# A residual input copied to the output early, with the dense results added to it by DMA

## The chip, the cores and the metric

One core of a Trainium2 chip runs the whole kernel. The metric is device microseconds for one execution. The time of the kernel before is the median of 3 runs.

## The reference

```python
h = jnp.maximum(_layernorm(x, axis=-1), 0.0)          # x: 100000 x 128, fp32
h = h @ W_in2f
Wij = (ssp(f_ij @ W_f1 + b_f1) @ W_f2 + b_f2) * rcut_ij[:, None]   # 25000 edges, 20 features
x_ij = h[idx_j] * Wij
agg = jax.ops.segment_sum(x_ij, idx_i, num_segments=n_atoms)
return x + (ssp(agg @ W_o1 + b_o1) @ W_o2 + b_o2)     # ssp(t) = softplus(t) - log 2
```

A graph layer: a message for each of 25,000 edges, summed into its target node, then a small dense network over all 100,000 nodes whose result is added to x. Messages matter to few nodes, but every node passes through the dense part and needs its own row of x.

## The kernel before

**Messages.** Edges are worked in 49 chunks of 512 (four tiles of 128). GpSimd first issues 196 indirect DMAs that gather the rows of x (L513). PE, ACT and DVE work out the messages chunk by chunk, already multiplied by W_o1, and leave them in rows_io. GpSimd then issues 196 scatters (L525): indirect DMAs that add 128 rows of 512 bytes each to agg in DRAM. Four semaphores, scattered[j], keep them in order: a scatter of tile j of a chunk waits until that of tile j of the chunk before has landed. Meanwhile the queue of SP clears agg (L356), asks for source indices of each chunk (next_src, L349) and for features of the later chunks (load_feats, L382). next_src waits on DVE's progress, six chunks back.

**Dense part.** The 100,000 nodes are cut into 98 blocks of 1024 rows (512 KB, 128 partitions of 4096 bytes); each block is two halves. For a half, PE transposes the aggregate (L826), ACT does exp and ln (L648, L653), DVE a min and max (L1156), PE the product with W_o2 (L690), and DVE adds the product to x in SBUF (add_rows, L1166), in place. SP loads aggregates (load_agg, L412) into seven slots, so at most seven blocks run ahead of PE. It loads x (load_x, L409) into XSLOTS = 37 slots and stores the finished blocks to out (store, L434). The first 37 blocks of x are loaded as soon as their slots are free of message data; the other LATE = 61 are loaded into a slot once its block has been stored (refill, paced by refills), and stores are held back by up to HELD blocks in the second half. FLIGHTS = 20 semaphores take turns over the loads and stores of x. The bias b_o2 is added by PE for the first EARLY = 12 blocks and by GpSimd for the others, in place in the x slot (L536), after its last scatter. Blocks 0 to 11 need aggregates of low nodes only and start before all scatters are done; block 12 and the following ones wait for agg_done, which GpSimd raises when the last scatter has landed.

Of the kernel before, what the change touches and what calls it, by code (L numbers as in the profile page):

```python
# [9 lines left out]
ALU = mybir.AluOpType  # L10
ACT = mybir.ActivationFunctionType

P = 128
NODES = 100000
EDGES = 25000
D = 128
# [8 lines left out]
TPC = 4  # L25
CHUNK = TPC * P
CHUNKS = -(-EDGES // CHUNK)
TILES = CHUNKS * TPC
GROUP = 7
# [14 lines left out]
ROWS = 1024  # L44
RPP = ROWS // P
BLOCK = RPP * D
BLOCKS = -(-NODES // ROWS)
HALVES = 2 * BLOCKS
ASLOTS = 7
# [6 lines left out]
EARLY = LOW_BLOCKS - 2  # L56
FIELDS = RBF + 3
PAY = 80
FBUFS = 4
FLIGHTS = 20  # L60
SCRATCH = 30

XROWS = CHUNKS // 2
# [3 lines left out]
XSLOTS = XROWS + XEDGE + XWORK + XSPARE  # L67
XFIRST = 16
LATE = BLOCKS - XSLOTS
EAGER = 14  # L70
HELD = 6
RING = 4
BACK = 3
BGROUP = 2 * ASLOTS
# [8 lines left out]
def gnn_layer(nc, x, src, dst, edge_attr, edge_weight, w_in2f, w_f1, b_f1, w_f2, b_f2, w_o1, b_o1, w_o2, b_o2, out):  # L83
# [4 lines left out]
    with ExitStack() as ctx:  # L88

        def sb(name, shape, dt=F32):  # L90
            return ctx.enter_context(nc.sbuf_tensor(name, shape, dt))
# [4 lines left out]
        def sem(name):  # L96
            return ctx.enter_context(nc.semaphore(name))
# [84 lines left out]
        x_sb = x_rows[0:XFIRST] + x_more + x_rows[XFIRST:]  # L182
# [16 lines left out]
        bo2_rows = sb("bo2_rows", [P, D])  # L199
# [22 lines left out]
        ps_z2, ps_o = bank[0:RING], bank[RING:7] + [ps_mask]  # L222
# [37 lines left out]
        src_in = [sem(f"src_in{c}") for c in range(GROUP)]  # L260
        x_in = [sem(f"x_in{k}") for k in range(FLIGHTS)]
        agg_in = [sem(f"agg_in{k}") for k in range(ASLOTS)]
        stored = [sem(f"stored{k}") for k in range(FLIGHTS)]

        bn_done = sem("bn_done")
        ln_step = sem("ln_step")
# [30 lines left out]
        o_ps = sem("o_ps")  # L297
        added = sem("added")
# [8 lines left out]
        def block_rows(ap, m):  # L307
            at = min(m * ROWS, NODES - ROWS) if isinstance(m, int) else m * ROWS
            return ap[bass.ds(at, ROWS), :].rearrange("(p r) d -> p (r d)", p=P)
# [8 lines left out]
        def _(sp):  # L318
# [60 lines left out]
            def load_feats(n):  # L379
                quarter, first = divmod(TPC * (n - NATURAL), PART)  # L380
                sp.wait_ge(fT_sb, max(NATURAL, n - FBUFS + 1))
                sp.dma_start(  # L382
                    feat_in_rows[n % FBUFS].rearrange("w (j c) -> w j c", c=P),
                    paid[first : first + TPC, :, quarter * P : (quarter + 1) * P].rearrange("j w c -> w j c"),
                ).then_inc(feat_in_dma[n % FBUFS], 16)
# [8 lines left out]
            for n in range(2 * GROUP, 4 * GROUP):  # L394
                next_src(n)
                first = PACED * GROUP + (n - 2 * GROUP) * CLEARS
                for zb in range(first, min(first + CLEARS, ZBLOCKS)):
                    clear(zb)
            sp.wait_ge(s_moved, 16)
            for n in range(4 * GROUP, CHUNKS):  # L400
                next_src(n)
                if n > NATURAL:
                    load_feats(n - 1)
            load_feats(CHUNKS - 1)

            def load_x(m, k):
                if m >= FLIGHTS:
                    sp.wait_ge(x_in[m % FLIGHTS], 16 * (m // FLIGHTS))
                sp.dma_start(x_sb[k], block_rows(x, m)).then_inc(x_in[m % FLIGHTS], 16)  # L409

# [16 lines left out]
            rows_left = list(range(XFIRST + len(x_more), XSLOTS))  # L427

            def store(m):
                new = (max(0, m * ROWS - (NODES - ROWS))) // RPP  # L430
                sp.wait_ge(added, 2 * m + 2)
                if m >= FLIGHTS:
                    sp.wait_ge(stored[m % FLIGHTS], 16 * (m // FLIGHTS))
                sp.dma_start(block_rows(out, m)[new:P, :], x_sb[m % XSLOTS][new:P, :]).then_inc(stored[m % FLIGHTS], 16)  # L434

            def refills(m):
                eager = max(0, min(m, EAGER) - 3)
                return min(LATE, eager + max(0, m - EAGER) * (LATE - EAGER + 3) // (XSLOTS + LATE - EAGER - 14))

            late, sent, asked = 0, 0, ASLOTS  # L440

            def refill(upto):
                nonlocal late
                while late < upto:
                    sp.wait_ge(stored[late % FLIGHTS], 16 * (late // FLIGHTS + 1))
                    load_x(late + XSLOTS, late % XSLOTS)
                    late += 1

            def more_agg(upto):
                nonlocal asked  # L450
# [12 lines left out]
            for m in range(EARLY):  # L463
                more_agg(min(m + ASLOTS + 1, LOW_BLOCKS))
                store(m)
                sent += 1
                refill(refills(m))
                if m % 2:
                    load_x_over_rows(rows_left[0], rows_left[0] - len(x_more))
                    rows_left.pop(0)  # L470
# [3 lines left out]
            sp.wait_ge(agg_done, 1)  # L474
            for m in range(EARLY, BLOCKS):
                more_agg(m + ASLOTS + 1)
                while sent <= m - min(HELD, max(0, m - BLOCKS // 2) // 6):
                    store(sent)
                    sent += 1
                refill(refills(m))  # L480
            assert late == LATE
            for m in range(sent, BLOCKS):
                store(m)
            for k in range(FLIGHTS):
                sp.wait_ge(stored[k], 16 * ((BLOCKS - 1 - k) // FLIGHTS + 1))

        @block.gpsimd
        def _(gp):  # L490
            gp.memset(ident[:, :], 0.0).then_inc(s_ident, 1)
            gp.memset(pair_mask, 0.0).then_inc(s_ident, 1)
            gp.memset(ident_bf[:, :], 0.0).then_inc(s_ident, 1)
            gp.wait_ge(s_ident, 3)
            gp.affine_select(out=ident_bf[:, :], in_=ident_bf[:, :], compare_op=ALU.not_equal, fill=1.0, base=0, pattern=[[-1, P]], channel_multiplier=1).then_inc(s_ident, 1)
            gp.affine_select(out=ident[:, :], in_=ident[:, :], compare_op=ALU.not_equal, fill=1.0, base=0, pattern=[[-1, P]], channel_multiplier=1).then_inc(s_ident, 1)

            gp.affine_select(out=pair_mask, in_=pair_mask, compare_op=ALU.is_ge, fill=1.0, base=-1, pattern=[[-1, CHUNK]], channel_multiplier=1).then_inc(s_ident, 1)
            gp.iota(dump_i, pattern=[[P, TPC]], base=DUMP, channel_multiplier=1).then_inc(s_iota, 1)
            gp.memset(ones_bf[:, :], 1.0).then_inc(s_iota, 1)  # L500
            gp.iota(lin_i, pattern=[[P, TPC]], base=0, channel_multiplier=1).then_inc(s_iota, 1)
            gp.iota(iota_i, pattern=[[1, CHUNK]], base=0, channel_multiplier=0).then_inc(s_iota, 1)

            gp.wait_ge(s_prep, 2)
            for t in range(TILES):
                chunk = t // TPC
                c = chunk % GROUP
                if t == SCRATCH * TPC:
                    gp.wait_ge(cols_set, 1)
                    gp.wait_ge(s_moved, 16)  # L510
                if t % TPC == 0 and chunk >= GROUP:
                    gp.wait_ge(gathered[c], 16 * TPC * (chunk // GROUP))
                gp.indirect_dma_start(  # L513
                    rows_io[:, t * D : (t + 1) * D], None, x[:, :], bass.IndirectOffsetOnAxis(dst_idx[:, t : t + 1], 0)
                ).then_inc(gathered[c], 16)

            gp.wait_ge(s_zero, 16 * (ZBLOCKS + 1))
            for t in range(TILES):
                chunk, j = divmod(t, TPC)
                if j == 0:  # L520
                    gp.wait_ge(msgs_ready, chunk + 1)
                    gp.wait_ge(rows_set, chunk + 1)
                if chunk:
                    gp.wait_ge(scattered[j], 16 * chunk)
                gp.indirect_dma_start(  # L525
                    agg[:, :], bass.IndirectOffsetOnAxis(agg_idx[:, t : t + 1], 0), rows_io[:, t * D : (t + 1) * D], None, compute_op=ALU.add
                ).then_inc(scattered[j], 16)
            for j in range(TPC):
                gp.wait_ge(scattered[j], 16 * CHUNKS)
            gp.sem_inc(agg_done, 1)  # L530


            for m in range(EARLY, BLOCKS):
                gp.wait_ge(x_in[m % FLIGHTS], 16 * (m // FLIGHTS + 1))
                rows = x_sb[m % XSLOTS].rearrange("p (r d) -> p r d", d=D)
                gp.tensor_tensor(rows, rows, bo2_rows[:, :].rearrange("p (a d) -> p a d", a=1).to_broadcast([P, RPP, D]), ALU.add).then_inc(biased, 1)  # L536


        @block.scalar
# [312 lines left out]
        def _(dve):  # L852
# [304 lines left out]

            def add_rows(b):
                m, k = divmod(b, 2)
                if k == 0 and m < EARLY:  # L1160
                    dve.wait_ge(x_in[m], 16)
                elif k == 0:
                    dve.wait_ge(biased, m - EARLY + 1)
                dve.wait_ge(o_ps, b + 1)
                rows = x_sb[m % XSLOTS][:, k * CHUNK : (k + 1) * CHUNK]
                dve.tensor_tensor(rows, ps_o[b % RING][:, :], rows, ALU.add).then_inc(added, 1)  # L1166
# [32 lines left out]
```

## Time and profile before

| | |
|---|---|
| median of 3 runs | 944.41 us (943.9 to 945.1) |
| the profiled execution's own time | 941.95 us |
| its span, first to last instruction | 940.1 us |
| busy: PE, PE weight loads, DVE, ACT, GpSimd | 77%, 67%, 68%, 55%, 75% |
| DMA | 250.56 MB, mean 267 GB/s |
| mean granted TensorE clock | 0.927 of full speed |

The page gives an average over stages with different limits, so it has to be read by stage: in its line of 40 slices a slice is 23.5 us, and a digit is the busy share in tenths. A packet is what a DMA engine moves in one piece; each DMA ends with a very small packet on each of the 16 engines, which the table counts as under 512 bytes. Engine times in the trace are starts and durations in us from the start of the span.

### The profile page before, as it was taken

To read this page: it belongs to the slowest core of one execution; us is meant where nothing else is said; L and a number is where in the kernel's file an instruction comes from. 1 tells how busy PE (TensorE), PEld (TensorE's weight loads), DVE (VectorE), ACT (ScalarE), POOL (GpSimd) and SP (SyncE) were. 2 spreads that over 40 slices of the span, in tenths; PEclk is the share of its full clock that TensorE was granted. 3 is DMA by queue.
4 is the path that set the end of the run, shared out by engine and by line. 5 is a ranking of instruction groups with operands and counts; after the bars stand their busy time and mean duration, and the time that the engine had idled before them with its cause. 6 is when DMAs were issued, how large, how long until landed. Compare 5 with 4: busy or idle time off the path is not lost.

```text
span 940.1 us, 17472 instructions
## 1 busy us (share of the span) xinstructions
PE 726.0 (77%) x5277; PEld 633.7 (67%) x5331; DVE 636.7 (68%) x2043; ACT 520.8 (55%) x988; POOL 701.6 (75%) x492
## 2 busy tenths in 40 slices
PE   1344899997998998988999926912988888888885
PEld 1112788886887887876777716912977777888885
DVE  5864777776776867767866623810977777777776
ACT  0312566553554564554665505811977777878784
POOL 7777777777738888888887887678999996555540
PEclk9965999998998999998999977965999999999998
DMA  5699687786754544554559589997999999999997
GB/s 161 207 388 390 216 294 249 296 316 251 298 180 59 70 63 53 84 79 66 79 74 334 100 247 349 340 360 195 366 418 419 420 419 420 419 420 420 418 420 302
DMA packets 102003, 250.56 MB, mean 267 GB/s; under 512 B 19226, under 2 KB 48361, under 8 KB 95678
## 3 DMA queue, kind: packets, MB, share of 16 engines
q1 hardware_dynamic: 67454, 224.34, 62.2%
q0 software_dynamic: 34496, 25.72, 18.0%
q14 instruction: 44, 0.36, 0.1%
q8 instruction: 9, 0.15, 0.1%
HBM read 132.80 MB, written 117.20 MB: 266 GB/s over the span
## 4 chain that ended last, share of the span: by engine, by line
DMA 35%; PE 33%; ACT 10%; issue 8%; DVE 5%; POOL 5%; SPq 2%; ACTq 1%; DVEq 0%; POOLq 0%
DMA agg_in_sb<-agg 20%; PE bank L690 11%; DMA agg<-rows_io,agg_idx 10%; PE bank L739 5%; POOL agg L525 5%; PE bank L727 5%; DMA paid<-rows_io 4%; PE bank L677 3%; ACT work_sb L602 3%; PE bank L826 3%; ACT work_sb L576 2%; ACT work_sb L580 2%; PE bank L716 2%; PE ps_mask L690 2%; PE bank L683 1%
## 5 line engine op out<-in xcount | busy, mean ns | idle before, releaser
L525 POOL DMA_INDIRECT agg<-rows_io,agg_idx x196 | 304.6, 1554 | 85.1 <-issue 53.4
L513 POOL DMA_INDIRECT rows_io<-in_x_dram,dst_idx x196 | 193.0, 985 | 61.3 <-issue 59.4
L1156 DVE SCALAR_TENSOR_TENSOR act<-act,bank 128x512 f32<-128x512 f32 x196 | 134.8, 688 | 132.1 <-ACT act L653 127.6
L648 ACT ACTIVATE act<-bank,ln 128x512 f32<-128x512 f32 x196 | 134.9, 688 | 126.2 <-PE bank L826 122.7
L826 PE MATMUL bank<-ident,agg_in_sb 128*128 128x128 f32 x784 | 122.2, 280 | 101.5 <-DMA agg_in_sb<-agg 101.5
L826 PEld LDWEIGHTS bank<-ident,agg_in_sb 128*128 128x128 f32 x784 | 91.7, 143 | 111.0 <-issue 66.4
L690 PE MATMUL bank<-wo,act 128*128 128x128 f32 x1176 | 156.5, 276 | 1.5 <-DVE act L1156 1.2
L536 POOL TENSOR_TENSOR rows_io<-rows_io,bo_rows 128x1024 f32<-128x1024 f32 x52 | 121.9, 2400 | 44.1 <-DMA rows_io<-in_x_dram 41.9
L690 PEld LDWEIGHTS bank<-wo,act 128*128 128x128 f32 x1176 | 145.5, 193 | 1.2 <-issue 0.4
L653 ACT ACTIVATE act<-act,half 128x512 f32<-128x512 f32 x196 | 139.5, 712 | 0.0
L716 PE MATMUL bank<-work_sb 128*128 128x512 f32 (+3 forms) x392 | 118.6, 446 | 0.4 <-DVE work_sb L1015 0.4
L1015 DVE SCALAR_TENSOR_TENSOR work_sb<-bank,per_edge,work_sb 128x128 f32<-128x128 f32 x196 | 55.2, 344 | 82.1 <-PE bank L690 82.1
L716 PEld LDWEIGHTS bank<-work_sb 128*128 128x128 f32 x392 | 74.3, 196 | 50.5 <-issue 20.9
L980 DVE SCALAR_TENSOR_TENSOR work_sb<-edge_sb,per_edge,ps_mask 128x512 f32<-128x512 int32 x196 | 95.5, 543 | 1.1 <-PE bank L716 1.1
L572 ACT ACTIVATE work_sb<-bank,ln 128x512 f32<-128x512 f32 x49 | 33.7, 687 | 97.2 <-PE bank L677 67.7
L727 PE MATMUL bank<-wo,work_sb 128*128 128x128 f32 x392 | 56.8, 288 | 20.7 <-ACT work_sb L580 20.7
L739 PE MATMUL bank<-rows_io,work_sb 128*128 (+1 forms) x576 | 72.2, 275 | 0.0
L727 PEld LDWEIGHTS bank<-wo,work_sb 128*128 128x128 f32 x392 | 47.4, 191 | 32.3 <-ACT work_sb L580 32.3
L739 PEld LDWEIGHTS bank<-rows_io,work_sb 128*128 128x128 f32 x576 | 68.1, 192 | 0.0
L1166 DVE TENSOR_TENSOR rows_io<-bank,rows_io 128x512 f32<-128x512 f32 x96 | 65.7, 684 | 0.0
L595 ACT ACTIVATE rows_io<-bank 128x512 f32 (+1 forms) x49 | 29.3, 597 | 64.3 <-PE bank L739 64.3
L690 PE MATMUL bank<-w,work_sb 128*128 128x128 f32 x392 | 53.0, 279 | 15.0 <-DVE work_sb L1032 12.6
(159 smaller groups left out, 1174.9 us busy)
## 6 DMA issues: line engine op xcount, KB each, us to landing
agg<-agg_in_sb SPq DMA_DIRECT2D x49, 1024.0 KB
agg_in_sb<-agg SPq DMA_DIRECT2D x98, 512.0 KB, 15.0
rows_io<-in_x_dram SPq DMA_DIRECT2D x64, 512.0 KB, 14.6
out_dram<-rows_io SPq DMA_DIRECT2D x64, 512.0 KB, 14.3
edge_sb<-src_padded SPq DMA_DIRECT2D x49, 256.0 KB, 3.6
edge_sb<-in_x_dram SPq DMA_DIRECT2D x21, 512.0 KB, 13.5
out_dram<-edge_sb SPq DMA_DIRECT2D x20, 512.0 KB, 13.1
work_sb<-in_x_dram SPq DMA_DIRECT2D x10, 512.0 KB, 14.3
```

The lines of the kernel that those rows point to most:

```text
L513: gp.indirect_dma_start(rows_io[:, t * D : (t + 1) * D], None, x[:, :], bass.IndirectOffsetOnAxis(dst_idx[:, t : t + 1], 0)).then_inc(gath ...
L525: gp.indirect_dma_start(agg[:, :], bass.IndirectOffsetOnAxis(agg_idx[:, t : t + 1], 0), rows_io[:, t * D : (t + 1) * D], None, compute_op= ...
L536: gp.tensor_tensor(rows, rows, bo2_rows[:, :].rearrange("p (a d) -> p a d", a=1).to_broadcast([P, RPP, D]), ALU.add).then_inc(biased, 1)
L648: act.activation(act2[u % RING][:, :], ps_z2[u % RING][:, :], ACT.Exp, bias=ln2[:, :]).then_inc(exp2, 1)
L653: act.activation(tile[:, :], tile[:, :], ACT.Ln, bias=half[:, :], scale=0.5).then_inc(log2, 1)
L690: mm = pe.matmul(tile, lhs[:, j * P : (j + 1) * P], w[:, :], start=parts is None, stop=True, skip_group_check=parts is not None)
L716: mm = pe.matmul(ps_sumT[:, j * P : CHUNK], msg[:, j * D : (j + 1) * D], pairs[j][:, :], start=j == 0, stop=True, skip_group_check=True,)
L727: mm = pe.matmul(ps_sum[:, j * D : (j + 1) * D], sumT[:, j * P : (j + 1) * P], wo1[:, :], start=j == 0, stop=True, skip_group_check=True,)
L739: mm = pe.matmul(ps_sum[:, to * D : (to + 1) * D], onward[i][:, to * P : (to + 1) * P], sent, start=False, stop=True, skip_group_check=True)
L826: tr = pe.transpose(ps_z2[u % RING][:, j * P : (j + 1) * P], agg_in_sb[:, slot, at : at + D], ident[:, :])
L980: op = dve.scalar_tensor_tensor(pairs[j][:, :], src_all[:, c, j * P :], src_now[:, k : k + 1], ps_mask[:, 0 : CHUNK - j * P], ALU.is_equal ...
L1156: dve.scalar_tensor_tensor(act2[k][:, :], act2[k][:, :], LOG_CAP, ps_z2[k][:, :], ALU.min, ALU.max).then_inc(act2_sb, 1)
```

## The change

- After the clears, SP's queue issues three copies from x to out, DRAM to DRAM, behind each request for source indices from the 29th chunk on, until the 61 blocks 37 to 97 are copied (copy_x). All count on one semaphore, copied.
- Loads of x for blocks 37 to 97 are gone (refill, refills, and the holding back of stores). SP stores blocks 0 to 36 plainly, each as soon as it is due.
- For blocks 37 to 97 DVE writes product plus bias into the slot, without x. GpSimd no longer adds the bias for them; it waits once for all copies, and then issues for each block a DMA that adds the slot to out in DRAM. SUMS = 8 semaphores take turns, so that eight of these are open at most.
- Before DVE writes a slot again it waits for the slot's last store or accumulating DMA, 37 blocks earlier.
- FLIGHTS goes from 20 to 14.

```diff
--- before.py
+++ after.py
@@ -57,7 +57,8 @@
 FIELDS = RBF + 3
 PAY = 80
 FBUFS = 4
-FLIGHTS = 20
+FLIGHTS = 14
+SUMS = 8
 SCRATCH = 30
 
 XROWS = CHUNKS // 2
@@ -67,8 +68,7 @@
 XSLOTS = XROWS + XEDGE + XWORK + XSPARE
 XFIRST = 16
 LATE = BLOCKS - XSLOTS
-EAGER = 14
-HELD = 6
+COPIES = 3
 RING = 4
 BACK = 3
 BGROUP = 2 * ASLOTS
@@ -261,6 +261,8 @@
         x_in = [sem(f"x_in{k}") for k in range(FLIGHTS)]
         agg_in = [sem(f"agg_in{k}") for k in range(ASLOTS)]
         stored = [sem(f"stored{k}") for k in range(FLIGHTS)]
+        copied = sem("copied")
+        summed = [sem(f"summed{k}") for k in range(SUMS)]
 
         bn_done = sem("bn_done")
         ln_step = sem("ln_step")
@@ -397,10 +399,19 @@
                 for zb in range(first, min(first + CLEARS, ZBLOCKS)):
                     clear(zb)
             sp.wait_ge(s_moved, 16)
+            def copy_x(m):
+                new = (max(0, m * ROWS - (NODES - ROWS))) // RPP
+                sp.dma_start(block_rows(out, m)[new:P, :], block_rows(x, m)[new:P, :]).then_inc(copied, 16)
+
+            to_copy = list(range(XSLOTS, BLOCKS))
+            assert COPIES * (CHUNKS - 4 * GROUP) >= LATE
             for n in range(4 * GROUP, CHUNKS):
                 next_src(n)
                 if n > NATURAL:
                     load_feats(n - 1)
+                for m in to_copy[0:COPIES]:
+                    copy_x(m)
+                to_copy = to_copy[COPIES:]
             load_feats(CHUNKS - 1)
 
             def load_x(m, k):
@@ -427,24 +438,12 @@
             rows_left = list(range(XFIRST + len(x_more), XSLOTS))
 
             def store(m):
-                new = (max(0, m * ROWS - (NODES - ROWS))) // RPP
                 sp.wait_ge(added, 2 * m + 2)
                 if m >= FLIGHTS:
                     sp.wait_ge(stored[m % FLIGHTS], 16 * (m // FLIGHTS))
-                sp.dma_start(block_rows(out, m)[new:P, :], x_sb[m % XSLOTS][new:P, :]).then_inc(stored[m % FLIGHTS], 16)
-
-            def refills(m):
-                eager = max(0, min(m, EAGER) - 3)
-                return min(LATE, eager + max(0, m - EAGER) * (LATE - EAGER + 3) // (XSLOTS + LATE - EAGER - 14))
-
-            late, sent, asked = 0, 0, ASLOTS
-
-            def refill(upto):
-                nonlocal late
-                while late < upto:
-                    sp.wait_ge(stored[late % FLIGHTS], 16 * (late // FLIGHTS + 1))
-                    load_x(late + XSLOTS, late % XSLOTS)
-                    late += 1
+                sp.dma_start(block_rows(out, m), x_sb[m]).then_inc(stored[m % FLIGHTS], 16)
+
+            asked = ASLOTS
 
             def more_agg(upto):
                 nonlocal asked
@@ -463,8 +462,6 @@
             for m in range(EARLY):
                 more_agg(min(m + ASLOTS + 1, LOW_BLOCKS))
                 store(m)
-                sent += 1
-                refill(refills(m))
                 if m % 2:
                     load_x_over_rows(rows_left[0], rows_left[0] - len(x_more))
                     rows_left.pop(0)
@@ -474,15 +471,10 @@
             sp.wait_ge(agg_done, 1)
             for m in range(EARLY, BLOCKS):
                 more_agg(m + ASLOTS + 1)
-                while sent <= m - min(HELD, max(0, m - BLOCKS // 2) // 6):
-                    store(sent)
-                    sent += 1
-                refill(refills(m))
-            assert late == LATE
-            for m in range(sent, BLOCKS):
-                store(m)
+                if m < XSLOTS:
+                    store(m)
             for k in range(FLIGHTS):
-                sp.wait_ge(stored[k], 16 * ((BLOCKS - 1 - k) // FLIGHTS + 1))
+                sp.wait_ge(stored[k], 16 * ((XSLOTS - 1 - k) // FLIGHTS + 1))
 
 
 
@@ -530,10 +522,20 @@
             gp.sem_inc(agg_done, 1)
 
 
-            for m in range(EARLY, BLOCKS):
+            for m in range(EARLY, XSLOTS):
                 gp.wait_ge(x_in[m % FLIGHTS], 16 * (m // FLIGHTS + 1))
                 rows = x_sb[m % XSLOTS].rearrange("p (r d) -> p r d", d=D)
                 gp.tensor_tensor(rows, rows, bo2_rows[:, :].rearrange("p (a d) -> p a d", a=1).to_broadcast([P, RPP, D]), ALU.add).then_inc(biased, 1)
+
+            gp.wait_ge(copied, 16 * LATE)
+            for m in range(XSLOTS, BLOCKS):
+                new = (max(0, m * ROWS - (NODES - ROWS))) // RPP
+                gp.wait_ge(added, 2 * m + 2)
+                if m >= XSLOTS + SUMS:
+                    gp.wait_ge(summed[(m - XSLOTS) % SUMS], 16 * ((m - XSLOTS) // SUMS))
+                gp.dma_start(block_rows(out, m)[new:P, :], x_sb[m % XSLOTS][new:P, :], accum_op=ALU.add).then_inc(summed[(m - XSLOTS) % SUMS], 16)
+            for k in range(SUMS):
+                gp.wait_ge(summed[k], 16 * ((LATE - 1 - k) // SUMS + 1))
 
 
         @block.scalar
@@ -1157,8 +1159,19 @@
 
             def add_rows(b):
                 m, k = divmod(b, 2)
+                if m >= XSLOTS:
+                    last_use, ring, rings = (m - XSLOTS, stored, FLIGHTS) if m < 2 * XSLOTS else (m - 2 * XSLOTS, summed, SUMS)
+                    if k == 0:
+                        dve.wait_ge(ring[last_use % rings], 16 * (last_use // rings + 1))
+                    dve.wait_ge(o_ps, b + 1)
+                    rows = x_sb[m % XSLOTS][:, k * CHUNK : (k + 1) * CHUNK].rearrange("p (r d) -> p r d", d=D)
+                    dve.tensor_tensor(
+                        rows, ps_o[b % RING][:, :].rearrange("p (r d) -> p r d", d=D),
+                        bo2_rows[:, :].rearrange("p (a d) -> p a d", a=1).to_broadcast([P, TPC, D]), ALU.add,
+                    ).then_inc(added, 1)
+                    return
                 if k == 0 and m < EARLY:
-                    dve.wait_ge(x_in[m], 16)
+                    dve.wait_ge(x_in[m % FLIGHTS], 16 * (m // FLIGHTS + 1))
                 elif k == 0:
                     dve.wait_ge(biased, m - EARLY + 1)
                 dve.wait_ge(o_ps, b + 1)
```

## Rows read from the trace of the kernel before

**Rows 1.** The page: the DMA lines of the 40 slices.
```profile
DMA  5699687786754544554559589997999999999997
GB/s 161 207 388 390 216 294 249 296 316 251 298 180 59 70 63 53 84 79 66 79 74 334 100 247 349 340 360 195 366 418 419 420 419 420 419 420 420 418 420 302
```

**Rows 2.** Busy time by stage (window, its length, busy us of each engine).
```profile
core 0: us, PE busy (x) PEld busy (x) DVE busy (x) ACT busy (x) POOL busy (x), PEclk, DMA share, GB/s
290.00:460.00 170.00, 153.73 (x1014) 128.47 (x1033) 123.72 (x560) 90.66 (x205) 142.04 (x92) 0.95 0.50 69
...
575.00:650.00 75.00, 38.25 (x318) 37.26 (x322) 33.00 (x51) 33.87 (x53) 54.93 (x37) 0.80 1.01 303
650.00:684.00 34.00, 30.46 (x256) 30.27 (x257) 25.75 (x40) 26.98 (x42) 34.00 (x15) 0.90 0.95 359
684.00:726.00 42.00, 34.76 (x299) 33.05 (x297) 31.49 (x49) 31.95 (x51) 42.00 (x19) 1.00 1.03 419
726.00:930.00 204.00, 173.76 (x1491) 166.30 (x1489) 160.71 (x251) 159.53 (x247) 124.82 (x54) 1.00 1.03 419
```

**Rows 3.** Chain of waits from 640 us: start, us, what.
```profile
649.56 3.22 DMA agg_in_sb<-agg
...
684.65 15.00 DMA agg_in_sb<-agg
...
894.61 15.77 DMA agg_in_sb<-agg
```

**Rows 4.** SP's queue in order of time: the stores of blocks 12 and 21.
```profile
659.35 0.34 SPq L434 DMA_DIRECT2D out_dram<-rows_io  x1
...
683.41 0.34 SPq L434 DMA_DIRECT2D out_dram<-edge_sb  x1
```

**Rows 5.** The scatters' line: durations in ns, idle time before them.
```profile
L525 POOL DMA_INDIRECT agg<-rows_io,agg_idx x196: 1552/1553/1624, 272.3 to 646.1; - x196
its engine sat idle before it (us, times) until:
  issue: 53.4, 174
```

**Rows 6.** GpSimd's waits from 290 to 480 us, then from 480 to 650 us.
```profile
POOL agg L525 <- DMA agg<-rows_io,agg_idx: 0.3, 1, 0.3
...
POOL agg L525 <- DMA agg<-rows_io,agg_idx: 16.2, 17, 2.0
```

**Rows 7.** SP's queue: requests for source indices, the 29th chunk's and the last.
```profile
274.85 20.85 SPq L349 DMA_DIRECT2D edge_sb<-src_padded  x3
...
491.38 0.33 SPq L349 DMA_DIRECT2D edge_sb<-src_padded  x1
```

**Rows 8.** DMA table, 700 to 750 us.
```profile
DMA packets 5752, 20.95 MB, mean 419 GB/s; under 512 B 638, under 2 KB 638, under 8 KB 5751
q1 hardware_dynamic: 5751, 20.95, 102.5%
```

**Rows 9.** GpSimd in order of time: first scatters of two chunks.
```profile
609.19 1.55 POOL L525 DMA_INDIRECT agg<-rows_io,agg_idx  x1 [1.68 <-DMA agg<-rows_io,agg_idx]
...
617.14 1.55 POOL L525 DMA_INDIRECT agg<-rows_io,agg_idx  x1 [0.82 <-DMA agg<-rows_io,agg_idx]
```

**Rows 10.** Groups of instructions: GpSimd's bias and DVE's addition.
```profile
L536 POOL TENSOR_TENSOR rows_io<-rows_io,bo_rows 128x1024 f32<-128x1024 f32 x52 | 121.9, 2400 | 44.1 <-DMA rows_io<-in_x_dram 41.9
...
L1166 DVE TENSOR_TENSOR rows_io<-bank,rows_io 128x512 f32<-128x512 f32 x96 | 65.7, 684 | 0.0
```

**Rows 11.** DMA table, 600 to 640 us: scatters beside plain transfers.
```profile
DMA packets 6393, 13.58 MB, mean 339 GB/s; under 512 B 726, under 2 KB 3420, under 8 KB 6391
...
q0 software_dynamic: 3040, 1.38, 28.2%
```

**Rows 12.** DMA table, 530 to 545 us: scatters alone.
```profile
DMA packets 1154, 0.53 MB, mean 35 GB/s; under 512 B 129, under 2 KB 1154, under 8 KB 1154
...
q0 software_dynamic: 1154, 0.53, 39.0%
```

## The prediction

> **What bounds the kernel now.** I read the page first, then the busy table by stage, the chain of waits, the waits of GpSimd, and last the DMA packets of single stretches. The page shows no engine at its limit over the whole span, but a DMA line that stays at 9 with about 420 GB/s through the last quarter [rows 1]. The stage table says the same in numbers: from 684 to 930 us the 16 DMA engines are 1.03 busy at 419 GB/s, while PE, DVE and ACT are 75 to 85% busy [rows 2]. In the chain of waits this stage is a string of aggregate loads of some 15 us each [rows 3], though such a load alone takes about 3.2 us: it stands in a queue. So the last 250 us are bound by DMA work: of the 98 blocks, each needs an aggregate load and a store of 512 KB, and 61 also a load of x.
>
> What the engines would do without that queue is seen just before: from 659.35 to 683.41 us ten blocks are handed to their stores, (683.41 − 659.35)/9 = 2.67 us apart, PE-bound [rows 4]. I use 2.66 us per block as the pace of the engines. The first of these ten is block 12, since twelve early blocks were stored before.
>
> Ahead of that, from 272 to 650 us, GpSimd sets the time: it issues 196 scatters of 1.55 us each with 0.30 us between them [rows 5]; up to 480 us it waits for practically nothing else, and from 480 to 650 us 16.2 us for its own earlier scatters to land [rows 6]. The DMA engines are only half busy there (0.50 from 290 to 460 us) [rows 2]. The profiled execution has a span of 940.1 us and a time of 941.95 us; the median of the runs shown is 944.41 us, 4.3 us over the span. I add 4.3 us to every span below. What this kernel's measurement can tell from no change is about 0.2%, 2 us.
>
> **The copies.** 61 copies of 512 KB, DRAM to DRAM, three behind each request for source indices from the 29th chunk on. In the trace these requests run from 274.85 to 491.38 us [rows 7]. At the price of a plain 4096-byte packet, worked out from the 50 us from 700: 102.5% × 16 × 50 us / (5751 − 638 = 5113) = 160 ns [rows 8], a block is 128 packets over 16 engines = 8 × 160 ns = 1.28 us, and 61 are 78 us spread over 217 us: 0.36 on top of 0.50 busy. There is room, and SP, which waits there, has time to issue them. What lies behind this cover is the scatter: each waits for the one four before it, 7.4 us earlier. Where transfers saturate the DMA engines, the scatters of a chunk start 617.14 − 609.19 = 7.95 us apart instead of 4 × 1.86 = 7.44, 0.5 us more [rows 5, 9]. Bounds of the cost: nothing, if a burst of three copies is over before the next scatters are due; and 0.5 us × 29 chunks of scatters in 217 us = 15 us, if the engines were always full. A burst is 3.8 us of a chunk's 8.6 us, nearer to nothing: I take 2 us. Without the hiding they would cost their 78 us.
>
> **What goes from the early dense blocks.** Eight eager loads of x between 585 and 620 us go, 8 × 1.28 = 10 us of DMA work, in a stretch that is 1.01 busy [rows 2]. The scatters' 16.2 us of waits shrink a little: between nothing and 16 us; most of these waits belong to loads that stay, so 2 us. This cancels the copies' 2 us, and the last scatter lands at 650 us as before.
>
> **SP, the rings, GpSimd, DVE: nothing.** FLIGHTS 20 to 14 only makes a load of x wait for one fourteen before, landed long ago. SP sends blocks 12 to 36 at once rather than held, and no refill stands ahead of an aggregate load. GpSimd loses 61 additions of 2.4 us (25 remain, 60 us from the last scatter, over by about 710 us) and gains 61 issues; even at a scatter's 1.86 us per issue that is less than a block's 2.66 us [rows 5, 10]. DVE's addition has the same shape and a PSUM source, 684 ns twice per block [rows 10]; its other operand is now the bias. If it were a tenth dearer, DVE would need 2.9 us per block and set the pace only where DMA does not. A block's x buffer is asked for again 37 blocks later, so DVE's new wait on a store (its softplus work and then PE would queue behind it) is met long before.
>
> **From block 12 to 37.** With no x loads left, DMA needs 2 × 1.28 = 2.56 us per block, less than the engines' 2.66. So block 37 is added, and the first accumulating store issued, at 659.35 + 25 × 2.66 = 726 us. By then the aggregate loads run seven or eight blocks ahead, some 45 are asked for.
>
> **From block 37 on** the removed load and store of x, 2 × 1.28 us, become one accumulating transfer that the trace does not show at this size. The nearest row is the scatter: also issued by GpSimd, also adding fp32 into DRAM, but 512 bytes to a packet. From 600 to 640 us: 28.2% × 16 × 40 us / (3420 − 726 = 2694 packets) = 67 ns each [rows 11]; where the engines are otherwise idle, 39.0% × 16 × 15 us / 1025 = 91 ns, start-up included [rows 12]. In bytes a plain packet moves 512 B in 20 ns. So an adding packet costs 47 ns more than its bytes. Lower bound for 4096 B: all 47 ns are per packet, 160 + 47 = 207 ns, 1.66 us per block. Upper bound: all is per byte, 8 × 67 = 536 ns, 4.29 us per block. My value: the destination has to be read as well before it can be written, a second pass of the same bytes, 40 of the 67 ns; the remaining 27 ns are per packet: 2 × 160 + 27 = 347 ns, 2.78 us per block. That is dearer than the 2.56 us that it replaces.
>
> This is also what the Trainium skill says (Collectives: The Full Stack, the section on the bandwidth ceiling): a reducing transfer is slower because it has two source reads on one ring, not because of the addition, and runs at about half the rate of a copy. By that alone the price would be 2 × 160 = 320 ns and the time 956 us; the scatter's 67 ns against 20 says that half the rate is not the whole of it at 512 bytes.
>
> **The sum.** After 726 us remain 98 − 45 = 53 aggregate loads, 53 × 1.28 = 68 us, and 61 × 2.78 = 170 us; the queues of SP and GpSimd share the engines, eight accumulating stores are open at once, so the engines stay full. The engines' own 61 × 2.66 = 162 us lie inside. The last landing adds 2 us: 726 + 68 + 170 + 2 = 966 us of span, 970 us in time, 2.7% slower. What was taken out of the full stage comes back as the second read, while the stretch to 726 us, which used to take x loads, runs with less to do.
>
> **Rivals.**
> *The adding is nearly free in long packets.* All the excess is per packet, 1.66 us. 68 + 101 = 169 us of DMA, just over the engines' 162: span 726 + 169 + 2 = 897, time 901 us, faster by 4.6%. For it: the packets are eight times longer, and one scatter row shows no share of bytes. Against it: bytes have to be read from DRAM. It decides below 61c = 940 − 726 − 68 − 2 = 144 us, c = 2.36 us, 295 ns a packet; between this and my value lies a continuum.
> *The adding goes byte by byte*, 536 ns: 68 + 262 = 330 us, span 1058, time 1062 us. For it: the only adding row has that rate, about 100 GB/s. Against: it leaves nothing per packet.
> *The copies hold up the scatters*: the 15 us bound, 970 + 13 = 983 us. For it: GpSimd is the bound there and waits exactly when transfers pile up [rows 6]. Against: over half of the time is free.
>
> **How the numbers follow.** Forecast (2.5 to 3.2 us per block: 953 to 995 us) 0.53; adding nearly free or at least under 2.36 us 0.27; per byte or nearly 0.10; copies hold up the scatters 0.07; something else 0.03. The range takes in the forecast, the scatter rival and the faster one down to its bound, and leaves the per-byte case out: 897 to 1010 us; the forecast's own is 953 to 995. Faster by over 0.2%: 0.27, within it 0.03, slower 0.70.
>
> **What would show it.** GpSimd's queue in the DMA table after 730 us: share × 16 × time over its 4096-byte packets gives the price, 347 ns if I am right, 207 or 536 by the rivals. The DMA line at 9 from 275 us at 0.8 to 0.9, the last scatter at 650 us within 3 us; block 37 added near 726 us; from there blocks 8 × (160 + 347) = 4.06 us apart, with PE waiting for aggregates. If blocks stay 2.7 to 2.9 us apart, or GpSimd's waits before 490 us grow by more than 5 us, I am wrong in that step.

## The result, and the profile after

The changed kernel takes 987.66 us (median of 4 runs, 986.8 to 988.29) against 944.7 us before: a ratio of 1.0455, 95% interval 1.0437 to 1.0473. It is 4.6% slower. The profiled execution has a span of 986.5 us against 940.1, 46.4 us more. I had forecast slower, 970 us; the time lies in the stated range, but 43 us were lost where I had counted 26, and not in the places where I had put them.

The table by stage of the changed kernel answers to [rows 2]:

```profile
core 0: us, PE busy (x) PEld busy (x) DVE busy (x) ACT busy (x) POOL busy (x), PEclk, DMA share, GB/s
290.00:460.00 170.00, 147.56 (x999) 122.80 (x998) 119.79 (x541) 86.53 (x196) 121.98 (x79) 0.95 0.79 202
...
575.00:650.00 75.00, 41.47 (x336) 40.22 (x336) 32.98 (x51) 35.48 (x55) 57.84 (x38) 0.80 0.94 268
650.00:684.00 34.00, 0.00 (x0) 0.00 (x0) 0.00 (x0) 0.00 (x0) 27.46 (x18) 0.50 0.51 87
684.00:726.00 42.00, 41.84 (x357) 41.84 (x358) 36.31 (x57) 37.88 (x59) 42.00 (x19) 0.94 0.96 361
726.00:930.00 204.00, 168.74 (x1449) 161.52 (x1448) 156.29 (x244) 156.42 (x242) 55.08 (x55) 1.00 1.05 297
```

From 290 to 460 us the DMA engines are 0.79 busy instead of 0.50: the copies. From 650 to 684 us, where the dense part used to run, PE, DVE and ACT do nothing at all: they wait for the last scatter. From 726 us on the DMA engines are full, 1.05 against 1.03 before, but move 297 GB/s where they moved 419. The 40 slices show the same fall against [rows 1]:

```profile
DMA  5699685985747974998997789956999999999998
GB/s 156 243 386 344 247 293 207 336 318 208 294 89 158 241 169 89 322 282 217 249 298 186 191 228 330 341 78 167 360 393 376 276 276 274 276 275 276 275 263 166
```

The scatters' line (L525 in [rows 5]) is now L517. Its first line has the times of the first and the last start:

```profile
L517 POOL DMA_INDIRECT agg<-rows_io,agg_idx x196: 1552/1553/1637, 275.1 to 677.5; - x196
...
  DMA agg<-rows_io,agg_idx: 51.9, 45
```

Before, the last scatter began at 646.1 us, now at 677.5: 31.4 us later. GpSimd waits 51.9 us for landed scatters, where it waited 16.5. From the last scatter's start to the end of the span it takes 309.0 us against 294.0. So the 46.4 us are 31.4 us ahead of the last scatter and 15.0 us behind it. Of the 31.4 us, 2.8 lie ahead of the first scatter (275.1 us against 272.3), so before any copy is issued; this first start lies between 272.3 and 276.9 us in the profiles of this case.

Most of these waits are new ones before 480 us. From 290 to 480 us GpSimd waited 0.3 us before [rows 6], and now:

```profile
POOL agg L517 <- DMA agg<-rows_io,agg_idx: 32.9, 23, 2.7
```

The prediction named more than 5 us of growth before 490 us as the sign that its step on the copies is wrong.

GpSimd in order of time from the last scatter on (start, us, and in brackets the idle time before and what ended it):

```profile
677.48 1.55 POOL L517 DMA_INDIRECT agg<-rows_io,agg_idx  x1 [0.30 <-issue]
681.00 9.29 POOL L528 TENSOR_TENSOR rows_io<-rows_io,bo_rows 128x1024 f32<-128x1024 f32 x4 [1.96 <-DMA agg<-rows_io,agg_idx]
...
758.13 0.94 POOL L536 DMA_DIRECT2D out_dram<-rows_io  x1 [18.88 <-DVE rows_io L1168]
760.48 0.88 POOL L536 DMA_DIRECT2D out_dram<-rows_io  x1 [1.41 <-DVE rows_io L1168]
...
942.08 0.85 POOL L536 DMA_DIRECT2D out_dram<-rows_io  x1 [2.95 <-DVE rows_io L1168]
945.88 0.85 POOL L536 DMA_DIRECT2D out_dram<-spare_sb  x1 [2.96 <-DVE spare_sb L1168]
```

The last scatter, the first bias addition, and then the accumulating stores. The first is issued at 758.1 us, 77 us after the additions began at 681.0; I had 726 − 650 = 76. The first ones come every 2.66 us, the later ones every 3.81 us (945.88 − 942.08 = 3.80). The waits name DVE as what GpSimd waits for, and PE in its turn waits for aggregates. What sets the pace is in the DMA table, 800 to 900 us:

```profile
DMA packets 7558, 27.53 MB, mean 275 GB/s; under 512 B 839, under 2 KB 839, under 8 KB 7556
...
q0 software_dynamic: 3777, 13.75, 68.8%
q1 hardware_dynamic: 3779, 13.76, 36.6%
```

q0 is GpSimd's queue: 68.8% × 16 × 100 us / (13.75 MB / 4096 B = 3357 packets) = 328 ns for an adding packet of 4096 bytes. q1 has the aggregate loads: 36.6% × 1600 us / 3359 = 174 ns, where plain packets took 160 on average before [rows 8]. The two queues moved as many packets each.

### The profile page after: what moved, and what is told of

Its sections match the earlier page's. It is cut to its first block, busy times and chain, and to the rows that moved or that the text cites. A ratio compares the mean times of both kernels' runs of the same rounds, so it can differ in the third digit from the quotient of the medians.

```text
span 986.5 us, 17408 instructions
## 1 busy us (share of the span) xinstructions
PE 730.7 (74%) x5331; PEld 634.5 (64%) x5331; DVE 634.8 (64%) x2043; ACT 520.2 (53%) x988; POOL 610.7 (62%) x492
## 4 chain that ended last, share of the span: by engine, by line
PE 36%; issue 23%; POOL 12%; ACT 10%; DMA 10%; DVE 4%; SPq 1%; ACTq 1%; DVEq 0%; POOLq 0%
PE bank L692 12%; POOL agg L517 7%; PE bank L741 6%; DMA agg<-rows_io,agg_idx 5%; PE bank L729 5%; POOL out_dram L536 5%; DMA paid<-rows_io 4%; ACT work_sb L604 4%; PE bank L679 3%; PE bank L828 3%; ACT work_sb L578 2%; ACT work_sb L582 2%; PE ps_mask L692 1%; PE bank L718 1%; PE bank L685 1%
## 5 line engine op out<-in xcount | busy, mean ns | idle before, releaser
L517 POOL DMA_INDIRECT agg<-rows_io,agg_idx x196 | 304.6, 1554 | 116.6 <-DMA agg<-rows_io,agg_idx 51.9
L536 POOL DMA_DIRECT2D out_dram<-rows_io x40 | 34.2, 855 | 120.0 <-DVE rows_io L1168 120.0
L604 ACT ACTIVATE work_sb<-rows_io,minus_mean 128x128 f32 (+1 forms) x196 | 62.0, 389 | 0.0
L998 DVE SCALAR_TENSOR_TENSOR work_sb<-edge_sb,last_before,bank 128x128 f32<-128x128 int32 x144 | 61.2, 474 | 0.0
```

The lines of the kernel that those rows point to most:

```text
L517: gp.indirect_dma_start(agg[:, :], bass.IndirectOffsetOnAxis(agg_idx[:, t : t + 1], 0), rows_io[:, t * D : (t + 1) * D], None, compute_op= ...
L604: op = act.activation(h[:, j * P : (j + 1) * P], rows_io[:, tile_cols(t)], ACT.Relu, bias=minus_mean[:, bass.ds(t, 1)])
```

## The experiments

The ratios are to the kernel before, run beside them on the same chip; its median was 942.54 us beside e1 to e4 and 944.58 us beside e5 to e8, so compare ratios rather than medians. This table splits each profiled span at the start of the last scatter; all values in us.

| kernel | median | ratio, 95% interval | span | last scatter at | waits for landed scatters | from there to the end |
|---|---|---|---|---|---|---|
| before | 944.7 | 1 | 940.1 | 646.1 | 16.5 | 294.0 |
| the change | 987.66 | 1.0455 [1.0437, 1.0473] | 986.5 | 677.5 | 51.9 | 309.0 |
| e1, no copies | 958.73 | 1.018 [1.0132, 1.0228] | 955.2 | 646.4 | 15.4 | 308.8 |
| e2, plain stores | 927.76 | 0.9845 [0.9805, 0.9885] | 925.0 | 676.5 | 51.3 | 248.5 |
| e3, copies in 4 KB pieces | 982.9 | 1.0435 [1.039, 1.048] | 980.7 | 671.6 | 39.8 | 309.1 |
| e4, before with copies | 974.47 | 1.0336 [1.0295, 1.0377] | 974.1 | 678.1 | 49.7 | 296.0 |
| e5, copies spread | 966.54 | 1.0251 [1.0222, 1.0279] | 964.1 | 655.2 | 22.6 | 308.9 |
| e6, adding 2 KB runs | 994.24 | 1.0525 [1.0483, 1.0568] | 992.4 | 679.0 | 51.2 | 313.4 |
| e7, before, x sooner | 941.68 | 0.9978 [0.996, 0.9996] | 939.6 | 645.2 | 14.5 | 294.4 |
| e8, e7 and four refills | 941.87 | 0.998 [0.9961, 0.9999] | 942.9 | 648.1 | 14.1 | 294.8 |

### e1: the copies left out

```diff
-                for m in to_copy[0:COPIES]:
-                    copy_x(m)
...
-            gp.wait_ge(copied, 16 * LATE)
```

> The 61 copies are left out, so 61 blocks of out hold no x; everything else is the changed kernel. Theory A (the copies hold up the scatters, and the scatters alone carry the 31 us by which the last scatter is late): the last scatter starts near 646 us again and the time falls by about 31 us, 988 to 957 us. Theory B (the scatters are late for another reason, such as the order of SP's requests or the smaller number of flights): it stays near 677 us and 988 us. By both, blocks stay 3.8 us apart once the accumulating stores set the pace.

Theory A holds. The scatters' line of this kernel:

```profile
L515 POOL DMA_INDIRECT agg<-rows_io,agg_idx x196: 1552/1554/1636, 274.0 to 646.4; - x196
...
  DMA agg<-rows_io,agg_idx: 15.4, 26
```

The last scatter starts at 646.4 us as before, and the span is 31.3 us shorter than that of the change. Behind the last scatter nothing changes (308.8 against 309.0 us). In the ratios the copies cost 2.75%, 26 us; from the first scatter to the last it takes 372.4 us here and 402.4 in the change, 30 us more.

### e2: the adding stores made plain

```diff
-... x_sb[m % XSLOTS][new:P, :], accum_op=ALU.add).then_inc(summed...
+... x_sb[m % XSLOTS][new:P, :]).then_inc(summed...
```

> The accumulating stores become plain stores of the same tiles from the same queue of GpSimd, so 61 blocks of out hold no x; the copies stay. If the second read of the adding packets (327 ns against some 160) is what makes blocks 3.81 us apart, the pace falls to the engines' 2.66 us, and from the last scatter to the end it takes 77 + 61 x 2.66 + 4 = 243 us instead of 305: time 988 - 62 = 926 us. If it is GpSimd's way of issuing or its queue that is slow, the pace stays above 3.5 us and the time above 970 us.

927.76 us, as the second read would have it. The busy table from the first of these stores on, with the columns of the table by stage:

```profile
758.00:900.00 142.00, 142.00 (x1284) 142.00 (x1282) 137.38 (x215) 138.40 (x215) 28.56 (x54) 1.00 1.01 396
```

PE is busy for all of 142.00 us and sets the pace. The same queue, the same number of DMAs and the same bytes written cost 60 us less (248.5 against 309.0). So it is the adding, not who issues.

This run also has the control for the other queue. Nothing adds here, and yet from 760 to 890 us the aggregate loads on q1 take 53.6% × 16 × 130 us / (26.45 MB / 4096 B = 6458 packets) = 173 ns, as many as beside the adding stores, and the plain stores on q0 161 ns:

```profile
q1 hardware_dynamic: 7267, 26.45, 53.6%
q0 software_dynamic: 7043, 25.66, 48.5%
```

So the 174 ns of the aggregate loads in the change are no effect of the adding beside them.

### e3: the copies in 4 KB pieces

```diff
+RUN = 8
...
+                pair, side = divmod(m - XSLOTS, 2)
+                at = (XSLOTS + 2 * pair) * ROWS
...
+                def every_other(ap):
+                    return ap[at : at + 2 * ROWS, :].rearrange("(p s r) d -> s p (r d)", s=2, r=RUN)[side]
...
+                sp.dma_start(every_other(out), every_other(x)).then_inc(copied, 16)
```

> The same bytes are copied by as many DMAs, but each takes every second 4 KB piece of two blocks, so that the copies can no longer go in packets of 32 KB (1.2 us each) and go in packets of 4 KB. Theory L (a scatter's small packets stand behind long ones): the scatters' waits fall back towards those of before, last scatter near 650 us, time 957 to 962 us. Theory V (what counts is how many bytes move beside the scatters): last scatter near 677 us and 985 to 990 us as in the changed kernel.

The DMA table from 300 to 480 us, first of the change, then of this kernel:

```profile
DMA packets 20139, 39.40 MB, mean 219 GB/s; under 512 B 6480, under 2 KB 16916, under 8 KB 19266
```

```profile
DMA packets 25951, 38.33 MB, mean 213 GB/s; under 512 B 6468, under 2 KB 17019, under 8 KB 25936
```

In the change 20139 − 19266 = 873 packets were larger than 8 KB (54 copies of 16 packets of 32 KB are 864), here 15. A packet of 32 KB costs about 1.4 us of a DMA engine, an estimate from this window: q1 is 54.7% busy in the change and 12.8% in e1 without copies, (54.7 − 12.8)% × 16 × 180 us / 864; I had expected 1.2. The pieces are short, and yet the last scatter still starts at 671.6 us:

```profile
L527 POOL DMA_INDIRECT agg<-rows_io,agg_idx x196: 1552/1554/1635, 273.1 to 671.6; - x196
...
  DMA agg<-rows_io,agg_idx: 39.8, 38
```

Theory L falls; Theory V missed too, by a little, with 671.6 us and 982.9 us where it had 677 and 985 to 990. The waits for landed scatters are 12 us shorter than in the change, but waits for other things are longer (7.7 us of them for DVE's indices), and counted from the first scatter to the last the stretch is only 4 us shorter, 398.5 against 402.4 us. The ratios can't be told apart (1.0435 against 1.0455).

### e4: the kernel before, with the copies

```diff
+                for m in to_copy[0:COPIES]:
+                    copy_x(m)
+                to_copy = to_copy[COPIES:]
...
             sp.wait_ge(agg_done, 1)
+            sp.wait_ge(copied, 16 * LATE)
```

> The kernel before, with the 61 copies to out added at the place where the change puts them; SP waits for all of them before it stores those blocks plainly over them. Nothing adds by DMA. If the copies alone make the scatters late, the last scatter starts near 677 us and the time is 944 + 31 = 975 us. If the delay needs something else of the change, it is 944 to 950 us.

974.47 us. The copies alone make the scatters late by as much as in the change, with no adding, with 20 flights, and with the old order of loads and stores (3.4% in the ratio, 32 us; 27 us from the first scatter to the last, 401.2 against 373.8):

```profile
L536 POOL DMA_INDIRECT agg<-rows_io,agg_idx x196: 1552/1553/1628, 276.9 to 678.1; - x196
...
  DMA agg<-rows_io,agg_idx: 49.7, 42
```

### e5: the copies one by one

When the copies go out shows why volume is not the whole answer. SP's queue in the changed kernel:

```profile
307.46 1.89 SPq L404 DMA_DIRECT2D out_dram<-in_x_dram  x3
...
351.19 1.77 SPq L404 DMA_DIRECT2D out_dram<-in_x_dram  x3
...
389.05 1.79 SPq L404 DMA_DIRECT2D out_dram<-in_x_dram  x3
...
392.20 2.15 SPq L404 DMA_DIRECT2D out_dram<-in_x_dram  x3
...
404.01 5.84 SPq L404 DMA_DIRECT2D out_dram<-in_x_dram  x3
```

Three copies every 8.7 us until 351 us; then none until 389 us, as SP waits 12 us for DVE before it asks for the next source indices, and then 23 us for ACT before it may load the next features. Its own waits from 340 to 420 us:

```profile
SPq L384 <- ACT featT L548: 23.0, 1, 23.0
```

Then five bursts, 15 copies, between 389 and 410 us. GpSimd beside this pile:

```profile
393.19 1.55 POOL L517 DMA_INDIRECT agg<-rows_io,agg_idx  x1 [0.30 <-issue]
395.05 1.55 POOL L517 DMA_INDIRECT agg<-rows_io,agg_idx  x1 [0.30 <-issue]
399.27 1.55 POOL L517 DMA_INDIRECT agg<-rows_io,agg_idx  x1 [2.67 <-DMA agg<-rows_io,agg_idx]
403.43 1.55 POOL L517 DMA_INDIRECT agg<-rows_io,agg_idx  x1 [2.61 <-DMA agg<-rows_io,agg_idx]
405.88 1.55 POOL L517 DMA_INDIRECT agg<-rows_io,agg_idx  x1 [0.90 <-DMA agg<-rows_io,agg_idx]
...
427.67 1.55 POOL L517 DMA_INDIRECT agg<-rows_io,agg_idx  x1 [1.79 <-DMA agg<-rows_io,agg_idx]
```

From 393.19 to 427.67 us twelve scatters are issued in 34.5 us; at 1.86 us each it would be 22.3. So the pile costs 12 us. Their time to landing in this stretch:

```profile
DMA to landing us min/median/max: 3.5/11.3/11.8
```

That is 11.3 us in the median, while the next scatter of the same semaphore is due after 7.44. Without copies (e1) it is 3.4 us in the same stretch:

```profile
DMA to landing us min/median/max: 3.2/3.4/5.5
```

At the regular bursts one scatter in four or five has to wait:

```profile
446.33 1.55 POOL L517 DMA_INDIRECT agg<-rows_io,agg_idx  x1 [1.56 <-DMA agg<-rows_io,agg_idx]
...
457.32 1.55 POOL L517 DMA_INDIRECT agg<-rows_io,agg_idx  x1 [2.02 <-DMA agg<-rows_io,agg_idx]
...
474.20 1.56 POOL L517 DMA_INDIRECT agg<-rows_io,agg_idx  x1 [1.23 <-DMA agg<-rows_io,agg_idx]
```

13 scatters from 446.33 to 474.20 us take 27.9 us instead of 24.2, which is 1.2 us for each of three bursts. With 13 bursts outside the pile that is some 16 us, and with the pile's 12 about the whole delay (an estimate). So this kernel spreads them, each behind a scatter that has landed:

```diff
+            def copy_x(m):
+                after = 4 + (m - XSLOTS) * 19 // 10
+                sp.wait_ge(scattered[after % TPC], 16 * (after // TPC + 1))
...
```

> The changed kernel with its 61 copies one by one: copy i is issued when scatter 4 + 1.9 i has landed, so one copy (1.2 us of the DMA engines) every 3.5 us instead of three at once, and none of the pile of 15 that went out in 20 us from 389 us on. Theory of bursts (scatters are late only because a burst of copies keeps them in flight for longer than the 7.4 us until the next of their semaphore is due): GpSimd's waits for landed scatters before 480 us fall from 33 us to under 5 us, the last scatter starts near 650 us and the time is 957 to 962 us. Theory of volume (each copied byte costs the scatters the same, wherever it goes): they stay about 30 us, time 982 to 988 us.

```profile
L527 POOL DMA_INDIRECT agg<-rows_io,agg_idx x196: 1552/1554/1635, 276.2 to 655.2; - x196
...
  DMA agg<-rows_io,agg_idx: 22.6, 29
```

```profile
DMA to landing us min/median/max: 6.7/7.0/8.1
```

The same 61 copies, 2.0% cheaper in time. Scatters of the stretch 386 to 430 us now land after 7.0 us in the median, just in time. The last scatter starts 22 us earlier than in the change, so what a copied byte costs the scatters depends on when it goes: the theory of volume falls. Two things limit this. The copies also start 20 us sooner, at 287 us, and fill the pause before 389 us, so that only 11 of them instead of 21 are issued from 386 to 430 us: the run doesn't separate single copies from a better use of the pause. And the theory of bursts missed its numbers, with waits of 7.2 us before 480 us where it had under 5, and 966.54 us where it had 957 to 962. The last scatter is still 9 us later than in e1; 2 of them lie ahead of the first scatter, before the first copy, and what the other 7 come from is not shown.

### e6: adding in runs of 2 KB

```diff
+                for k in range(2):
+                    half = slice(k * CHUNK, (k + 1) * CHUNK)
+                    gp.dma_start(block_rows(out, m)[new:P, half], x_sb[m % XSLOTS][new:P, half], accum_op=ALU.add)...
```

> The changed kernel, but each of the 61 blocks is added by two DMAs of 2 KB per partition instead of one of 4 KB. From 65 ns at 512 bytes and 327 ns at 4096, a straight line gives 28 ns per packet and 73 ns per 1024 bytes, so 177 ns at 2048: 16 packets, 2.84 us per block instead of 2.62, blocks 4.03 us apart instead of 3.81, and 10 to 13 us more time, 998 to 1001 us. If the cost were per byte alone (rival), nothing changes, 988 us; if a packet's fixed part were larger at this size, more than 1005 us.

The DMA table from 800 to 900 us:

```profile
DMA packets 11063, 29.87 MB, mean 299 GB/s; under 512 B 1242, under 2 KB 1242, under 8 KB 11059
...
q0 software_dynamic: 5707, 10.38, 56.3%
q1 hardware_dynamic: 5352, 19.45, 51.8%
```

56.3% × 1600 us / (10.38 MB / 2048 B = 5068 packets) = 178 ns: the price lies on the line, about 30 ns a packet and 73 ns per 1024 bytes, nearly twice the 160/4 = 40 ns of a plain packet. The time missed its range of 998 to 1001 us, with 994.24, and the part behind the last scatter grew by only 4.4 us. The step that failed is the pace. The two queues move nearly as many packets each here (5068 and 4749 without the very small ones), but an adding packet is now half as long, so the aggregate loads get ahead: PE is busy for all of the 100 us and is done at 915 us, and the adding stores run on alone. Their table from 930 to 960 us:

```profile
q0 software_dynamic: 3370, 6.13, 112.8%
```

A share over 100% means that packets overlap in time. It is 1.13 here, 1.08 while both queues run, and 1.05 in the change. The work of 53 × 8 × 174 ns + 61 × 16 × 178 ns = 248 us, divided by the mean share of 1.10 (759 to 985 us), is 225 us; in the change 234 us by 1.05 are 223 us (758 to 980). So a larger overlap makes up for most of the 14 us of dearer packets; that is worked out, not tested.

### e7 and e8: can the kernel before gain from this?

```diff
+                if n in SOON_AT:
+                    load_x_over_rows(SOON_AT[n], SOON_AT[n])
```

> The kernel before, without copies or adding, but 14 of its first 16 loads of x, which went out in one burst at 494 us, are issued one by one between 307 and 491 us, each as soon as its slot is free. By the theory of bursts the scatters' waits at 495 to 520 us (some 2 to 3 us) go and nothing new appears: 0.2 to 0.4% faster. If these waits are made up by others before 650 us, no change.

0.2% faster (0.9978, 0.996 to 0.9996), the lower end of what was expected and at the edge of what can be told: waits for landed scatters fell by only 2 us, from 16.5 to 14.5.

```diff
+            refill(EARLY)
             sp.wait_ge(agg_done, 1)
```

> As e7_before_x_soon, and four more refills of x (blocks 45 to 48) are issued before the last scatter has landed, in the stretch from 637 to 650 us where the DMA engines are half idle. They leave the stage that is bound by DMA work: 4 x 1.28 = 5 us less there, so 0.5% on top of the other kernel. If they only hold up the last scatters, or the aggregate loads behind them, nothing is won or it gets slower.

Nothing on top. GpSimd's wait between its last scatter and its first bias addition, in e7 and then in e8:

```profile
POOL rows_io L544 <- DMA agg<-rows_io,agg_idx: 2.1, 1, 2.1
```

```profile
POOL rows_io L545 <- DMA agg<-rows_io,agg_idx: 6.4, 1, 6.4
```

The refills made the last scatters land 4 us later after their issue, which is about what four loads less were to win. Both kernels are ahead of the one before by 0.2%, and their intervals reach from nothing to 0.4%.

## Why the prediction was right, and where it was wrong

**The copies: wrong, and this is most of the miss.** The step said 2 us, with 15 us as its upper bound; it was 26 to 32 us by the ratios of e1 and e4, 31 and 32 us in the start of the last scatter. Three things failed in it. First, I read [rows 7] wrongly: the request at 274.85 us is that of the 26th chunk, not the 29th; the copies began at 307 us. The heading of [rows 7] has the same mistake. Second, I spread them evenly over the stretch, though the order of SP's queue decides: it waits for DVE and for ACT until 389 us and then sends 15 copies in 20 us. The trace of before had it, since the requests for source indices pause there from 362 (274.85 + 87.51) to 385 us, in its list of SP's queue in order of time:

```profile
274.85 87.51 SPq L349 DMA_DIRECT2D edge_sb<-src_padded  x10
...
385.04 0.47 SPq L349 DMA_DIRECT2D edge_sb<-src_padded  x1
```

Third, my bound took 0.5 us per chunk of scatters as what full DMA engines cost; twelve scatters beside the pile lost 12 us, 4 us per chunk, and even a regular burst cost 1.2 us. Room in the average (0.50 + 0.36) said nothing of a scatter that has 7.44 us to land. The rival "the copies hold up the scatters", given 0.07, was the right mechanism at half its size, and its 983 us came nearest. What makes a scatter land late beside copies, the wait for a DMA engine or for the memory, no run here tells apart.

**The early dense blocks: small, as said.** With no copies the waits went from 16.5 to 15.4 us, where I had counted 2 us.

**Up to block 37: right in length.** 77 us from the first bias addition, 76 forecast; it began 31 us late. DVE, GpSimd's issues (0.85 us each), fewer flights and SP's order cost nothing that shows: in e1 the last scatter and in e2 the pace of 2.66 us are those of before.

**The price of adding: right in kind, a little too dear.** 328 ns against 347. I had added 27 ns to two full plain packets of 160. With 174 ns for the plain ones beside them, 53 × 8 × 174 ns + 61 × 8 × 328 ns = 74 + 160 = 234 us of packets from block 37 to the end; the span gives 986.5 − 758.1 = 228 us, as packets overlap, and I had forecast 240. So the part behind the last scatter was forecast 10 to 12 us too long and that ahead of it 31 us too short. That the time lies within 953 to 995 us, the range of the forecast's own price of adding, is luck: the copies' delay has no place in that range, and the two misses partly cancel.

The Trainium skill (Collectives: The Full Stack, the section on the bandwidth ceiling) has a reducing transfer of a collective cost two source reads on one ring and not the addition. By that rule, an estimate, an adding packet of 4096 bytes takes 2 × 160 = 320 ns, and the trace agrees with 328; at 512 bytes it would be 40 ns, and the trace has 67 [rows 11].

**The rivals.** "Nearly free in long packets" (207 ns) and "byte by byte" (536 ns) are both shown wrong by the same row. The pace was 3.81 us where I had 4.06: the packets of a block take 8 × (174 + 328) ns = 4.02 us, and they overlap (1.05 busy), 4.02/1.05 = 3.82. [Rows 8] had an overlap too, 1.025, that the sum left out.

**Two smaller slips.** The 4.3 us between span and time came from a profiled execution that was 2.5 us faster than the median; here it is 1.2 us, so the span was missed by 20.5 us and the time by 17.7. And the scatters' rate is 512 B × 16 / 67 ns = 122 GB/s and not about 100; nothing rests on it.

**The gain that was looked for** is therefore not there by construction: a load and a store of x cost 2 × 1.28 = 2.56 us of the DMA engines, an adding store 8 × 328 ns = 2.62 us. Where the 15 us behind the last scatter come from can be estimated: the kernel before had issued eight of the 61 late loads of x by then, so 61 adding stores, 160 us, stand in place of 61 stores and 53 loads, 114 × 1.28 = 146 us: 14 us more. Without the second read the same plan gives 927.76 us (e2), but then x is missing.

## What to carry to other kernels

A store that added cost the DMA engines here what a load and a store cost, 2.62 against 2.56 us a block; it saves nothing where these engines are the bound, however early the base was copied. Before moving transfers into a stretch with free DMA time, look for what there waits on a landing, how long it has until the next is due, and in what bursts the issuing queue will really send them; a free share of the average does not show that. Copies can be spread by waiting for landed work of the other queue (it gave back 22 of 31 us here).

## What the runs showed of the hardware

- Adding fp32 into DRAM costs about 30 ns a packet and 73 ns per 1024 bytes on each DMA engine: 67 ns at 512 bytes [rows 11], 178 at 2048 (e6), 328 at 4096 (the change).
- A copy of 512 KB from DRAM to DRAM, contiguous on both sides, went in 16 packets of 32 KB (the change). Cut into packets of 4 KB (e3) the scatters' stretch got 4 us shorter; issued at other times (e5) the last scatter came 22 us earlier.
- Packets of 4096 bytes of the aggregate loads take 174 ns beside adding stores and 173 beside plain ones of GpSimd's queue (e2), where the mean of loads and stores in SP's queue alone is 160 [rows 8].
- Where both queues had work, they moved nearly as many packets each: 3357 and 3359 of 4096 bytes (the change), 5068 of 2048 bytes and 4749 of 4096 (e6).
- Issuing one adding store takes GpSimd 0.85 us (the change), a plain one 0.53 us (e2, median).
